# Rearranged slots in the maxima's loop of a graph and mixture-of-experts kernel

## The chip, the cores and the metric

The kernel runs on one core of a Trainium2 chip. The metric is device time in microseconds (us) of one execution; lower is better. The core has TensorE (PE in the profile, with its weight loads as PEld), VectorE (DVE), ScalarE (ACT), GpSimd (POOL) and the queue of SyncE (SP), and 16 DMA engines. Each engine takes its instructions in the order in which the program wrote them. Engines wait for each other by semaphores.

## The reference

The input is x (8 graphs, 1024 nodes, 128 features) and adj (8 x 1024 x 1024, 0 or 1, density 1/64). Cut to what matters:

```
n = layernorm(x)
for each node i:
    idx   = the first 25 neighbours j of i (adj[i, j] != 0), by rising j
    agg   = max over idx of n[j];  if degree(i) <= 25: agg = max(agg, 0)
x1 = x + relu(concat(n, agg) @ W + b)
m  = layernorm(x1)
logits = m @ gate_w + gate_b           # 16 experts
top 2 experts of each node, softmax of their two logits as weights
moe = sum of weight * (relu(m @ w1[e] + b1[e]) @ w2[e] + b2[e])
out = x1 + (layernorm(m + moe) * gamma + beta)
```

## The kernel before, in words

The change is in `maxima_and_tokens`. It handles 8192 nodes as 16 groups of 512 (groups 0 to 15, two per graph). The maxima of a group come from matmuls: an edge matrix in float16 (`edge`, made from the adjacency by `edges`, L1176) is numbered within runs of 128 source nodes by a matmul (`code_run`, L790, copied out by ScalarE, L1006), VectorE makes from it one 0/1 mask per rank (`build_mask`, L1222), and a matmul with the parts of n (high and low float16) and a mask picks one neighbour of each node. Six ranks in each of eight runs are picked. Part of the picks come in pairs of `unit_ps` banks, each read by one VectorE maximum (`use`, L1242), part as a running maximum inside PSUM (`chain`, L814 to L825, with a ReLU by ScalarE, L1051, between the steps).

The loop goes by slots. A group has 11 slots, so slot number `now` is group times 11 plus u; the text writes 9.3 for slot 3 of group 9. In a slot TensorE does one step of the chain for both banks (8 matmuls of 512 columns), one unit (4 such matmuls; 16 in slot 10), and up to one matmul of `code_run` and what else the slot functions put there. There are two unit banks: a unit's matmuls wait until the maximum two units back has been taken (semaphore `unit_used`). So TensorE can be about two units ahead of VectorE and no more.

Side work hangs on the same slots, and the slot functions (`degrees_slot`, `flags_slot`, `place_slot` and so on) give for each piece the slot in which each engine does it:

- **degrees**: 32 one-column matmuls into `misc_ps` (`count_degrees`, L799), copied by `keep_degrees` (L1230) one slot later at that slot's start.
- **heavy rows**: a row with more than 25 neighbours, or with more than the ranks hold, is done again by a gather. For four groups at a time (pair p, p = 0 to 3: groups 4p to 4p+3) `flag_heavy` (ten small VectorE instructions, L1270 to L1281) marks them, `place_heavy` (L862) numbers them, `read_places` (L1285 to L1287) reads these numbers, `choose` (16 compares, L1295) builds a selection, `number_heavy` (L871) and `name_rows` (L1304 to L1306) turn it into row numbers, GpSimd fetches those adjacency rows (`rows_of_heavy`, L696), `score_heavy` (L1311) waits for that transfer, four MAX8 (L1314) with three replacements between (L1317) find the first 25 neighbours, GpSimd gathers these (`gather_heavy`, L710, 25 indirect DMAs), VectorE reduces them (`reduce_heavy`, L1331, and `split_heavy`, L1336 to L1338), TensorE spreads the result over the nodes (`spread_heavy`, L893, L894) and VectorE writes it into the maxima (`mend`, L1346). Two transposes (`turn_heavy`, L878, and `mark_heavy`, L885) are four steps each.
- **tokens**: group q goes through the dense steps five groups later: `lin` (L914 to L919, waits for `mended`), `make_x1` (L1367), layer norm, `logits` (L934), `find_top` (L1399 to L1408), `choose_experts` ("pick", L1413 to L1427), `spots` (L942 to L946, which waits for what "pick" made), `make_slots` (L1431 to L1444) and eight scatter DMAs by GpSimd (L723).

`misc_ps` is one PSUM bank that degrees, place, number, turn, mark, logits and spot take in turn. Each user waits for the reader of the user before it (`await_misc`), in the order of the slots. This is why a late reader on VectorE holds up TensorE. After group 15 the dense steps of the last five groups run with nothing beside them ("the tail"), then the experts' matmuls and the results.

## Time and profile before

| what | us |
|---|---|
| median of 3 runs (range) | 1070.74 (1070.56 to 1071.88) |
| the profiled execution's own time | 1074.33 |
| its span | 1072.2 |
| TensorE busy | 838.4 (78%) |
| VectorE busy | 786.8 (73%) |
| ScalarE busy | 557.7 (52%) |
| GpSimd busy | 402.9 (38%) |

The groups' loop fills the span from about 28 to 685, the tail lasts to about 785, and the experts and the results the rest. The page's slices of the span show TensorE at seven to nine tenths of busy time in its slices 2 to 25, at its full clock in nearly all, with VectorE at six to nine tenths beside it. Busy time of TensorE is that of pipelined matmuls whose ends are modelled: a 512-column matmul lasts 0.38 us in a row and the next starts 0.22 us after it.

### The profile page before, as it was taken

The page shows a single profiled execution, that of the slowest core. Times are in us where ns is not written, and L with a number is a line of the kernel's source. Part 1 is how long each engine was busy: PE and PEld are TensorE (multiplying, and loading weights), DVE is VectorE, ACT ScalarE, POOL GpSimd, SP SyncE. Part 2 cuts the span into 40 slices and gives each one's busy share as a digit, 9 for nine tenths or more (in the row PEclk, how much of TensorE's full clock was granted, in tenths as well). Part 3 has the DMA queues.
Part 4 walks back from the last instruction along what each step waited for, and adds up shares of the span by engine and source line. Part 5 has one row for each costly group of instructions (what it writes and reads, how often), then busy time and mean ns, then how long its engine had stood idle before and what let it go on. Part 6 is the DMA issues. An engine that isn't in the chain of part 4 may idle for free. (4 is left out here: it accounts for less than half of the span.)

```text
span 1072.2 us, 17159 instructions
## 1 busy us (share of the span) xinstructions
PE 838.4 (78%) x4909; PEld 481.2 (45%) x4909; DVE 786.8 (73%) x2008; ACT 557.7 (52%) x1273; POOL 402.9 (38%) x386
## 2 busy tenths in 40 slices
PE   4888889979899979899998878866108888888452
PEld 1333334434435435345444343545108877877110
DVE  4567689877698887798877977654816777766398
ACT  5464644744655744755763435432106555555386
POOL 0000000630012684303376024765726777777100
PEclk9899999989999989999998999856559999999697
DMA  6453122322112322221231011551213333332573
GB/s 211 141 162 113 60 99 79 96 64 79 60 62 87 100 84 67 77 101 60 77 83 42 4 37 28 134 160 41 83 32 94 105 103 102 105 100 88 168 214 104
DMA packets 97120, 99.36 MB, mean 93 GB/s; under 512 B 12857, under 2 KB 71362, under 8 KB 96898
## 3 DMA queue, kind: packets, MB, share of 16 engines
q1 hardware_dynamic: 81682, 70.22, 22.3%
q0 software_dynamic: 12480, 26.63, 7.8%
q10 hardware_dynamic: 2864, 1.39, 0.5%
q8 instruction: 42, 0.69, 0.3%
q14 instruction: 52, 0.43, 0.1%
HBM read 70.72 MB, written 27.48 MB: 92 GB/s over the span
## 5 line engine op out<-in xcount | busy, mean ns | idle before, releaser
L1242 DVE TENSOR_TENSOR best<-unit_ps,best 128x1024 f32<-128x1024 f32 x144 | 175.8, 1221 | 107.5 <-PE unit_ps L856 104.6
L1051 ACT ACTIVATE chain_ps<-chain_ps 128x512 f32<-128x512 f32 x288 | 163.4, 582 | 147.1 <-PE chain_ps L825 146.3
L723 POOL DMA_INDIRECT rows_in<-token_rows,slot x128 | 138.0, 1078 | 136.6 <-DVE slot L1444 100.0
L855 PE MATMUL unit_ps<-shared,parts 128*128 128x512 f16 x448 | 173.9, 388 | 8.6 <-DVE best L1242 5.7
L856 PE MATMUL unit_ps<-shared,parts 128*128 128x512 f16 x448 | 173.3, 387 | 0.0
L710 POOL DMA_INDIRECT heavy_got<-scaled_table,heavy_nbr x100 | 115.8, 1158 | 147.3 <-DVE heavy_nbr L1323 118.0
L1927 POOL DMA_INDIRECT chosen_rows<-o_sb,target x144 | 144.4, 1003 | 67.5 <-DVE o_sb L2034 34.0
L814 PE MATMUL chain_ps<-shared,parts 128*128 128x512 f16 x320 | 126.8, 396 | 10.7 <-ACT chain_ps L1051 9.6
L815 PE MATMUL chain_ps<-shared,parts 128*128 128x512 f16 x320 | 126.5, 395 | 0.0
L1992 ACT ACTIVATE hT<-h_ps,params_at 128x128 f32<-128x128 f32 x288 | 82.4, 369 | 71.8 <-PE h_ps L1953 71.8
L1006 ACT CAST shared<-rank_ps 128x512 f16<-128x512 f32 x120 | 70.9, 591 | 90.3 <-PE rank_ps L790 88.2
L1222 DVE TENSOR_SCALAR shared<-shared 128x4096 f16<-128x4096 f16 x96 | 117.0, 1230 | 0.6 <-ACT shared L1000 0.6
L823 PE MATMUL chain_ps<-shared,parts 128*128 128x512 f16 x288 | 113.7, 395 | 0.0
L825 PE MATMUL chain_ps<-shared,parts 128*128 128x512 f16 x288 | 113.5, 394 | 0.0
L2012 DVE COPY params_at<-shared 128x643 f32 x144 | 74.1, 516 | 37.1 <-issue 18.2
L1953 PE MATMUL h_ps<-xT,params_at 128*128 128x128 f32 x576 | 81.9, 286 | 19.2 <-issue 12.4
L696 POOL DMA_INDIRECT heavy_got<-in_adj,heavy_adj_row x4 | 4.0, 1007 | 242.0 <-DVE heavy_adj_row L1306 241.7
L1953 PEld LDWEIGHTS h_ps<-xT,params_at 128*128 128x128 f32 x576 | 71.0, 194 | 31.8 <-issue 25.3
L1963 PE MATMUL o_ps<-params_at,hT 128*128 128x128 f32 x576 | 76.2, 275 | 0.3 <-ACT hT L1992 0.3
L855 PEld LDWEIGHTS unit_ps<-shared,parts 128*128 128x128 f16 x448 | 44.8, 100 | 65.0 <-issue 8.4
L1963 PEld LDWEIGHTS o_ps<-params_at,hT 128*128 128x128 f32 x576 | 70.1, 192 | 0.5 <-ACT hT L1992 0.5
L856 PEld LDWEIGHTS unit_ps<-shared,parts 128*128 128x128 f16 x448 | 44.7, 100 | 54.9 <-issue 4.7
(183 smaller groups left out, 1319.6 us busy)
## 6 DMA issues: line engine op xcount, KB each, us to landing
adj_sb<-in_adj_t SPq DMA_DIRECT2D x31, 1024.0 KB, 5.3
x_in<-rows_in SPq DMA_DIRECT2D x144, 65.0 KB
got<-chosen_rows SPq DMA_DIRECT2D x31, 256.0 KB, 3.2
scaled_table<-n_next SPq DMA_DIRECT2D x8, 512.0 KB, 3.2
out<-y SPq DMA_DIRECT2D x16, 256.0 KB, 2.2
chosen_rows<-o_sb,target POOLq DMA_INDIRECT x144, 2.3
rows_in<-token_rows,slot POOLq DMA_INDIRECT x128, 2.4
shared<-in_L_ffn_w SPq DMA_DIRECT2D x1, 2048.0 KB, 10.1
```

The source lines that it names most:

```text
L710: pool.indirect_dma_start(out=got[:, k, :], out_offset=None, in_=tables[pair].rearrange("b r c -> (b r) c"), in_offset=bass.IndirectOffset ...
L723: pool.indirect_dma_start(out=rows_in, in_=m_all[:, q * GT + a, :], in_offset=None, out_offset=bass.IndirectOffsetOnAxis(ap=slot[:, q % SL ...
L814: t_.matmul(dst, parts[:, h, HI, run, :], m, start=(s == 0), stop=False, skip_group_check=True)
L815: ins = t_.matmul(dst, parts[:, h, LO, run, :], m, start=False, stop=(s == STEPS), skip_group_check=True)
L855: t_.matmul(dst, parts[:, h, HI, run, :], m, start=(run == runs[0]), stop=False)
L856: ins = t_.matmul(dst, parts[:, h, LO, run, :], m, start=False, stop=(run == runs[-1]))
L1051: s_.activation(chain_ps[:, bank, :], chain_ps[:, bank, :], ACT.Relu).then_inc(relued, 1)
L1222: v.tensor_scalar(mask[:, rank % MASK_RING, :, :], code[:, q % CODE_RING, :, :], HIT + rank + 1, None, ALU.is_equal).then_inc(mask_made, 1)
L1242: v.tensor_tensor(mine, unit_ps[n % 2][:], mine, ALU.max).then_inc(unit_used, 1)
L1927: pool.indirect_dma_start(out=chosen_rows, in_=o_sb[:, slot, u, :], in_offset=None, out_offset=bass.IndirectOffsetOnAxis(ap=target[:, slot ...
L1953: ins = t.matmul(h_ps[k % 2][:, f, u, :], at[:, k % AT_RING, u, W1_AT + f * P:W1_AT + (f + 1) * P], xT[:, k % 2, u, :], start=True, stop=True)
L1963: ins = t.matmul(o_ps[k % 2][:, u, :], hT[:, k % 2, f, u, :], at[:, k % AT_RING, u, W2_AT + f * C:W2_AT + (f + 1) * C], start=(f == 0), st ...
```

## The change

Nothing is computed differently. Pieces of the side work move between slots, and `read_places` moves from the end to the start of its slot on VectorE. For pairs 0 to 2 (pair 3 keeps its own slots):

- degrees from slot 4 to slot 1 of a group, their copy from 5 to 2;
- flags of pair 0 from 2.1 to 2.0, of pairs 1 and 2 from 6.1 and 10.1 to 5.3 and 9.3;
- place from x.3 to x.2, its reading from the end of x.4 to the start of x.3, the 16 compares from 5, 5 and 6 in slots 4, 5 and 7 to 4 each in slots 3, 4, 6 and 7;
- number from x.8 to x.9, `name_rows` and the fetch of the adjacency rows from x.9 to x.10;
- the first MAX8 from slot 1 to 2 and the last with the start of the gather from slot 1 to 0;
- turns and marks (marks of pair 3 too) from slots 3, 5, 7, 8 to 3, 6, 8, 9;
- the reduction from slots 1 and 3 to 3 and 4, its split from 3 to 4, the mending halves from 4 and 6 to 5 and 7;
- `spots`, `make_slots` and the scatters of groups 0 to 8 two slots later (x.2 and x.3 to x.4 and x.5).

```
         def degrees_slot(t):
...
-            return (t - RANKED_AHEAD) * UNITS + 4
+            return (t - RANKED_AHEAD) * UNITS + 1
...
         def flags_slot(p):
-            return heavy_slot(p, 1, 7) if p == LAST else heavy_slot(p, 2, 1)
+            return heavy_slot(p, 1, 7) if p == LAST else heavy_slot(p, 2, 0) if p == 0 else heavy_slot(p, 1, 3)
...
         def place_slot(p):
-            return heavy_slot(p, 1, 8) if p == LAST else heavy_slot(p, 2, 3)
+            return heavy_slot(p, 1, 8) if p == LAST else heavy_slot(p, 2, 2)
...
         def number_slot(p):
-            return heavy_slot(p, 2, 3 if p == LAST else 8)
+            return heavy_slot(p, 2, 3 if p == LAST else 9)
...
         def reduce_slot(p, part):
...
-            return heavy_slot(p, 5, 1 if part < 2 else 3)
+            return heavy_slot(p, 5, 3 if part < 2 else 4)
...
+                for p in range(PAIRS):
+                    if now == read_slot(p):
+                        read_places(p)
                 for step, run_step in (("x1", make_x1), ("keep_logits", keep_logits), ("slots", make_slots)):
```

The token steps' table changes with it (spot 18 to 20, slots 19 to 21), and one line more in `token_slot` keeps group 9's spot and slots where they were. By that line the numbers of the changed kernel are one higher in all the functions behind it.

**Degrees, place and spot on TensorE, group 10.** Before, from the end of 10.2 to 10.4 (L942 to L946 are the spots, L862 place, L799 degrees, L855 a unit, L903 a transpose of the token steps, L790 a code matmul):

```order
L790 MATMUL rank_ps<-edge,cnt 128x512 [waits code_read]
L942 MATMUL misc_ps<-both,cnt 128x64 [waits run_ready,both_ready,logits_kept]
...
L946 MATMUL misc_ps<-run,cnt 128x64
...
L790 MATMUL rank_ps<-edge,cnt 128x512 [waits code_read]
L862 MATMUL misc_ps<-heavy,cnt 128x16 [waits heavy_flags_made,spot_read]
...
L855 MATMUL unit_ps<-shared,parts 128x512 [waits mask_made,unit_used]
...
L799 MATMUL misc_ps<-cnt,edge 128x1 [waits heavy_place_read]
L799 MATMUL misc_ps<-cnt,edge 128x1 x31
L903 MATMUL rank_ps<-const,n_grp 128x128 [waits n_taken,code_read]
```

and now, from 10.1 to 10.4, with the same names one line lower (L800 degrees, L863 place, L943 to L947 spots):

```order
L791 MATMUL rank_ps<-edge,cnt 128x512 [waits code_read]
L800 MATMUL misc_ps<-cnt,edge 128x1 [waits logits_kept]
L800 MATMUL misc_ps<-cnt,edge 128x1 x31
...
L791 MATMUL rank_ps<-edge,cnt 128x512 [waits code_read]
L863 MATMUL misc_ps<-heavy,cnt 128x16 [waits heavy_flags_made,degrees_kept]
...
L791 MATMUL rank_ps<-edge,cnt 128x512 [waits code_read]
...
L856 MATMUL unit_ps<-shared,parts 128x512 [waits mask_made,unit_used]
...
L904 MATMUL rank_ps<-const,n_grp 128x128 [waits n_taken,code_read]
L943 MATMUL misc_ps<-both,cnt 128x64 [waits run_ready,both_ready,heavy_place_read]
...
L947 MATMUL misc_ps<-run,cnt 128x64
```

Degrees come ahead of place, so place no longer stands between them, and the spots stand two slots later, behind the transpose.

**Naming and scoring the heavy rows on VectorE, 6.9 to 7.2.** L1304 to L1306 name the rows, L1176 is an edge matrix, L1247 to L1255 close the group's maxima, L1222 are masks, L1399 and L1413 start "top" and "pick", L1311 scores, L1314 is a MAX8. Before:

```order
L1176 TENSOR_SCALAR edge<-adj_sb 128x2048 [waits adj_in1]
L1304 TENSOR_SCALAR heavy_second<-misc_ps 128x1 [waits heavy_adj_in,heavy_numbered]
L1306 TENSOR_SCALAR heavy_adj_row<-misc_ps,const 128x1
...
L1247 TENSOR_TENSOR best<-chain_ps,best 128x1024 [waits unit_used,chain_done]
L1242 TENSOR_TENSOR best<-unit_ps,best 128x1024 [waits unit_used,unit_done]
...
L1222 TENSOR_SCALAR shared<-shared 128x4096 [waits code_read,chain_done]
L1222 TENSOR_SCALAR shared<-shared 128x4096 [waits code_read,unit_done]
L1399 MAX top<-logit 128x8 [waits logits_kept]
...
L1311 SCALAR_TENSOR_TENSOR heavy_score<-heavy_got,heavy_pri 128x1024 [waits heavy_adj_in]
L1314 MAX heavy_top<-heavy_score 128x8 [waits heavy_steps]
L1413 COPY token_rows<-pickf 128x4 [waits lin_done,pick_steps,heavy_steps]
```

and now (L1305 to L1307 name, L1312 scores, L1231 copies the degrees, L1315 is the MAX8):

```order
L1248 TENSOR_TENSOR best<-chain_ps,best 128x1024 [waits unit_used,chain_done]
L1243 TENSOR_TENSOR best<-unit_ps,best 128x1024 [waits unit_used,unit_done]
...
L1223 TENSOR_SCALAR shared<-shared 128x4096 [waits code_read,chain_done]
L1305 TENSOR_SCALAR heavy_second<-misc_ps 128x1 [waits heavy_adj_in,heavy_numbered]
L1307 TENSOR_SCALAR heavy_adj_row<-misc_ps,const 128x1
L1223 TENSOR_SCALAR shared<-shared 128x4096 [waits code_read,unit_done]
L1400 MAX top<-logit 128x8 [waits logits_kept]
...
L1312 SCALAR_TENSOR_TENSOR heavy_score<-heavy_got,heavy_pri 128x1024 [waits heavy_adj_in]
...
L1231 COPY degrees<-misc_ps 128x32 [waits degrees_counted]
L1243 TENSOR_TENSOR best<-unit_ps,best 128x1024 [waits first_kept,unit_done]
L1223 TENSOR_SCALAR shared<-shared 128x4096 [waits code_read,mask_used]
L1315 MAX heavy_top<-heavy_score 128x8
```

The names stand behind the closing of the group and one of two masks, one mask and "top" ahead of the scoring that waits for their transfer; the MAX8 has gone behind the next unit's maximum.

**Reducing the gathered rows on VectorE, 13.1 to 13.5.** L1331 are the steps of the reduction, L1338 ends the split, L1346 mends, L1242 is a unit's maximum, L1444 ends `make_slots`. Before:

```order
L1331 TENSOR_TENSOR heavy_got<-heavy_got 128x1536 [waits heavy_gathered]
L1331 TENSOR_TENSOR heavy_got<-heavy_got 128x768 [waits heavy_steps]
...
L1423 TENSOR_REDUCE group_sum<-both 128x16 [waits both_ready]
...
L1242 TENSOR_TENSOR best<-unit_ps,best 128x1024 [waits first_kept,unit_done]
L1222 TENSOR_SCALAR shared<-shared 128x4096 [waits code_read,mask_used]
...
L1444 CAST slot<-spotf 128x8 [waits scattered2,spot_steps]
L1242 TENSOR_TENSOR best<-unit_ps,best 128x1024 [waits first_kept,unit_done]
L1331 TENSOR_TENSOR heavy_got<-heavy_got 128x384
...
L1338 TENSOR_TENSOR heavy_parts<-heavy_most,heavy_parts 128x128 [waits heavy_steps]
L1242 TENSOR_TENSOR best<-unit_ps,best 128x1024 [waits unit_used,unit_done]
...
L1346 COPY_PREDICATED token_rows<-heavy_chosen_T,unit_ps 128x2x512 [waits agg_made,heavy_columns_kept,unit_done]
```

and now (L1332, L1339, L1347, L1243, and L1231 the degrees' copy):

```order
L1424 TENSOR_REDUCE group_sum<-both 128x16 [waits both_ready]
...
L1231 COPY degrees<-misc_ps 128x32 [waits degrees_counted]
L1243 TENSOR_TENSOR best<-unit_ps,best 128x1024 [waits first_kept,unit_done]
L1223 TENSOR_SCALAR shared<-shared 128x4096 [waits code_read,mask_used]
L1243 TENSOR_TENSOR best<-unit_ps,best 128x1024 [waits first_kept,unit_done]
L1332 TENSOR_TENSOR heavy_got<-heavy_got 128x1536 [waits heavy_gathered]
L1332 TENSOR_TENSOR heavy_got<-heavy_got 128x768 [waits heavy_steps]
L1243 TENSOR_TENSOR best<-unit_ps,best 128x1024 [waits unit_used,unit_done,heavy_steps]
L1223 TENSOR_SCALAR shared<-shared 128x4096 [waits code_read,mask_used]
L1332 TENSOR_TENSOR heavy_got<-heavy_got 128x384
...
L1339 TENSOR_TENSOR heavy_parts<-heavy_most,heavy_parts 128x128 [waits heavy_steps]
...
L1347 COPY_PREDICATED token_rows<-heavy_chosen_T,unit_ps 128x2x512 [waits agg_made,heavy_columns_kept,unit_done]
```

The wide steps stand behind two units' maxima and next to the narrow ones, with only a maximum and a mask between.

## Rows read from the trace of the kernel before

In the windows the columns are the stretch, its length, the busy us (and instructions) of PE, PEld, DVE, ACT and POOL, the granted clock, the DMA share and GB/s; a stretch goes from the start of the maximum of slot 10 to that of the next group. In the timelines they are start, length, engine, line, instruction, count and the idle time before.

**Rows 1.** Windows, groups 2, 3, 5, 6, 7, 9, 10, 13, 14

```profile
104.40:149.40 45.00, 36.54 (x196) 16.08 (x196) 32.84 (x75) 24.07 (x43) 0.84 (x1) 0.92 0.21 66
149.40:183.00 33.60, 32.49 (x189) 15.14 (x188) 31.45 (x32) 18.89 (x33) 0.27 (x1) 1.00 0.22 76
217.30:262.90 45.60, 39.04 (x201) 18.46 (x200) 33.55 (x55) 18.58 (x35) 7.64 (x7) 0.89 0.19 61
262.90:304.70 41.80, 37.72 (x225) 18.96 (x224) 31.53 (x66) 26.26 (x51) 0.92 (x1) 0.96 0.20 63
304.70:346.00 41.30, 38.67 (x229) 19.46 (x228) 37.03 (x67) 22.81 (x45) 9.27 (x9) 0.96 0.23 76
384.90:431.10 46.20, 39.25 (x217) 19.27 (x215) 36.89 (x79) 20.72 (x41) 25.61 (x21) 0.93 0.26 79
431.10:474.20 43.10, 38.12 (x231) 18.91 (x230) 34.49 (x90) 26.57 (x51) 9.55 (x9) 0.96 0.23 75
554.00:600.00 46.00, 38.69 (x219) 19.14 (x218) 36.48 (x82) 20.62 (x42) 23.74 (x22) 0.93 0.12 34
600.00:646.40 46.40, 37.24 (x206) 18.15 (x204) 36.63 (x79) 18.14 (x35) 9.81 (x9) 0.96 0.08 23
```

**Rows 2.** Waits of TensorE from 104 to 685: sum, times, longest

```profile
PE misc_ps L942 <- issue: 23.5, 9, 6.1
...
PE misc_ps L799 <- DVE heavy_place L1287: 5.6, 2, 2.8
...
PE unit_ps L893 <- DVE heavy_parts L1338: 2.5, 2, 2.3
PE misc_ps L871 <- DVE heavy_chosen_T L1295: 2.5, 1, 2.5
PE misc_ps L862 <- DVE degrees L1230: 1.4, 1, 1.4
```

**Rows 3.** Timeline of TensorE in 9.2 and 9.3: start, length, instruction, idle before

```profile
398.55 0.21 PE L942 MATMUL misc_ps<-both,cnt 128*128 128x64 f16 x1 [6.05 <-issue]
...
398.72 0.61 PE L814 MATMUL chain_ps<-shared,parts 128*128 128x512 f16 x1
...
402.11 0.63 PE L855 MATMUL unit_ps<-shared,parts 128*128 128x512 f16 x1
...
403.74 0.38 PE L814 MATMUL chain_ps<-shared,parts 128*128 128x512 f16 x1
...
404.38 0.38 PE L825 MATMUL chain_ps<-shared,parts 128*128 128x512 f16 x1
```

**Rows 4.** Timeline of VectorE in 9.1 to 9.4

```profile
395.00 2.75 DVE L1331 TENSOR_TENSOR heavy_got<-heavy_got 128x1536 f32<-128x1536 f32 x2 [2.58 <-DMA heavy_got<-scaled_table,heavy_nbr]
...
404.86 1.33 DVE L1331 TENSOR_TENSOR heavy_got<-heavy_got 128x384 f32<-128x384 f32 x3
...
407.05 1.22 DVE L1242 TENSOR_TENSOR best<-unit_ps,best 128x1024 f32<-128x1024 f32 x1
```

**Rows 5.** Timeline of VectorE: first and last of ten flag instructions, 6.1

```profile
268.27 0.28 DVE L1270 TENSOR_REDUCE total<-degrees 128x16 f32<-128x128 f32 x1
...
270.17 0.17 DVE L1281 TENSOR_TENSOR heavy_before<-heavy_upto,heavy 128x16 f16<-128x16 f16 x1
```

**Rows 6.** Timeline of VectorE and GpSimd: names, fetch, masks, scoring, 6.9 to 7.1

```profile
302.72 0.21 DVE L1306 TENSOR_SCALAR heavy_adj_row<-misc_ps,const 128x1 int32<-128x1 f32 x1
...
303.78 0.94 POOL L696 DMA_INDIRECT heavy_got<-in_adj,heavy_adj_row  x1 [77.01 <-DVE heavy_adj_row L1306]
...
307.85 2.35 DVE L1222 TENSOR_SCALAR shared<-shared 128x4096 f16<-128x4096 f16 x2
...
311.42 1.22 DVE L1311 SCALAR_TENSOR_TENSOR heavy_score<-heavy_got,heavy_pri 128x1024 f16<-128x1024 int32 x1
```

**Rows 7.** The fetch of adjacency rows (L696), from issue to landing

```profile
DMA to landing us min/median/max: 4.3/5.2/5.6
```

**Rows 8.** Timeline of VectorE: the scoring of pair 3 in 14.6

```profile
629.53 1.22 DVE L1311 SCALAR_TENSOR_TENSOR heavy_score<-heavy_got,heavy_pri 128x1024 f16<-128x1024 int32 x1 [5.42 <-DMA heavy_got<-in_adj,heavy_adj_row]
```

More of the change, by code:

```diff
@@ L112 @@
 TOKEN_STEPS = {"n": -3, "turn_n": -2, "lin": 0, "x1": 1, "stats": 1, "std": 2, "scale": 3, "m": 4,
[L113 removed]
+               "turn_m": 10, "logits": 11, "keep_logits": 12, "top": 16, "pick": 17, "spot": 20, "slots": 21}
 TOKEN_STEPS_LATE = {"n": -3, "turn_n": -2, "lin": 0, "x1": 1, "stats": 1, "std": 1, "scale": 2, "m": 2,
```

18 lines of the change are left out of this document (8 added, 10 removed).

## Prediction

> **What bounds the kernel now.** I read the windows of the groups first, then the waits of TensorE in the loop, then the timelines around the longest of them. A group without trouble is bounded by TensorE: the slots of a middle group hold about 140 matmuls of 512 columns, and four of them start 0.64 us / 3 = 0.215 us apart [rows 3], which gives 30.2 us; degrees, transposes, lin and logits bring it to about 36, and the waits for ScalarE around slots 0 and 1 to 37 or 37.5. The windows are longer: 45.6, 41.8, 41.3, 46.2, 43.1, 46.0 and 46.4 us in groups 5, 6, 7, 9, 10, 13 and 14, with VectorE busy for 31.5 to 37.0 us in each [rows 1]. So both engines are nearly full, TensorE a little more, and the missing 4 to 9 us of a group are places at which TensorE stands because a piece of VectorE's side work is in front of what it waits for.
>
> The waits name these places [rows 2]. The spots (L942) wait 23.5 us in nine groups, longest 6.1; the profile calls their releaser "issue", but they wait for what "pick" made: in 9.2 they start at 398.55, and on VectorE "pick" stood behind a reduction of 2.75 us that began at 395.00, having itself waited 2.58 us for its gather [rows 3, 4]. Degrees (L799) wait 2.8 us in groups 6 and 10 for the reading of the places, number (L871) 2.5 us and place (L862) 1.4 us in group 2, and the spread of pair 0 (L893) 2.3 us. A long wait costs more than itself: after the 6.05 us one the granted clock is the lower level, 1.2 GHz, and eight chain matmuls take from 398.72 to 402.11, 3.39 us where they take 1.73 at 2.4 GHz; by 403.74 the pitch is 0.215 again [rows 3]. That is 1.7 us for the chain and some 0.5 for the unit behind it.
>
> **The change part by part.** I walk one group after the other, slot by slot, with each engine's durations: 2.81 us of TensorE for a slot (13 matmuls), 4.5 for slot 10, 0.8 for degrees, 2.2 for lin; on VectorE 1.15 us for a maximum or a mask back to back (two masks are 2.35 [rows 6]), 1.25 for a MAX8, a replacement, the scoring or "top", 2.75 for the two wide reduction steps, 2.2 for the narrow ones with the split (404.86 to 407.05) [rows 4], 2.1 for the flags (from 268.27 to 270.17 + 0.17) [rows 5]. TensorE may be two units ahead. Time is counted from the start of the maximum of slot 10 to the next one, as the windows are.
>
> - **Spots two slots later (groups 7 to 15).** "Pick" in x.1 is done long before x.4, so the 23.5 us of waits and the low clock behind the six of them above 2 us go. What hides them now: nothing, they are free if VectorE keeps up.
> - **Degrees to slot 1, place and reading ahead of them.** In groups 6 and 10 the flags are gone from slot 1, place finds the degrees copied at the start of slot 2, its reading stands at the start of slot 3, before VectorE waits for the unit. The 2.81 us wait and 1.1 us of low clock go, and in group 10 also a spot wait of 1.1. Group 6: -4.2; group 10: -5.4. VectorE has 3.0 and 4.2 us in slots 4 and 6 against 3.3 and 5.4 of TensorE, so nothing comes instead.
> - **Group 2.** Place no longer waits for the copy of degrees (1.4 us and 1.8 of low clock), and number in 2.9 finds the compares of 2.7 done (2.5 and 1.7). Walked through: unit 10 ends 7.0 us earlier. -7.0.
> - **Names to slot 10, scoring left in slot 1 (pairs 0 to 2).** This is the edit that costs. In 6.9 the last name started at 302.72, GpSimd issued at 303.78, and the scoring came at 311.42 [rows 6], 7.6 us later, so the fetch, 5.2 us in the middle of four [rows 7], was hidden. Now the names end some 4.9 us after the maximum of slot 10 began. Behind them stand one mask (1.15) and "top" (1.3; for pair 0 the mask alone). The data are there 0.9 + 5.2 = 6.1 us after the names: VectorE stands 3.6 us in 7.1 and 11.1 and 4.9 us in 3.1. Behind the waiting scoring are queued pick, the degrees' copy and the maximum of slot 2; for these wait the turn of slot 3 (misc_ps) and unit 4. In groups 7 and 11 TensorE gives 1.2 us at the turn, 0.5 at the second turn and 1.4 behind lin, which takes all that the spot (2.3 + 1.6) gave: 0 and -0.3. Group 3 had no spot and its VectorE is full (31.45 of 33.60 [rows 1]): the walk ends at 37.2 us for 33.6. +3.6.
> - **Reduction to slots 3 and 4, spread to 5 and 7.** The gather is landed before 13 us past slot 10, at which the reduction now comes, so VectorE's waits for it (three, the one of pair 1 is 2.58 us [rows 4]) go and the maximum of slot 2 is no longer behind them. But now 2.75 us, in 5.3 and 9.3 with 2.1 us of flags behind them, and 2.2 us in slot 4 stand ahead of the spread on TensorE in slot 5, which waits for the split. The walk for group 9: reduction at 397.8, flags done 402.7, split done 407.2; TensorE is at the spread at 401.8. It stands 5.4 us and runs the next 3 us at the low clock. Of the 8.2 us that the spot gave, 1.2 are left. Group 5: the same, -0.7. Group 13, with no flags in it, stands 2.7 us, and loses 1.2 at place of pair 3 behind the later mending: -2.2.
> - **Group 14.** Pair 3's fetch waited for the scatter that was ahead of it, and its scoring 5.42 us for the fetch [rows 8]. The scatter is now behind the fetch. Against it, the spots in 14.4 now stand behind number 3 in misc_ps and wait for its reader, the names, at the end of VectorE's 14.4: 3.6 us and a low clock. Net -3.0.
> - **Group 15.** The spot's 2.2 us and 1.7 of low clock go, VectorE has no masks or edges left to make and follows: -3.9.
> - **Groups 4, 8 and 12.** Turn, mark and MAX8 moves shift equal work within a slot or two: -1.0 together. The tail, the experts and the results are untouched and follow the loop's end; the scatters that start two slots later end before the tail needs GpSimd.
>
> The Trainium skill has a rule against the price of the scoring: "DMA: Bandwidth & Descriptors", section "Anatomy of one DMA — SWDGE (gpsimd) path", puts a DMA of GpSimd at about 2.0 us plus its bytes over 436 GB/s. For these 512 KB that would be 3.2 us, an estimate; the trace does not agree, it has 4.3 at least and 5.2 in the middle [rows 7]. By the rule the three stands would be 2 us shorter each and the sum up to 6 us larger.
>
> Sum: -7.0 + 3.6 - 0.7 - 4.2 + 0 - 1.2 - 5.4 - 0.3 - 2.2 - 3.0 - 3.9 - 1.0 = -25.3 us. Against the profiled execution, 1074.33 us, that is 1049.0; it ran 3.6 us above the median of 1070.74, and against the median it is 1045.4.
>
> Bounds: each new stand can be nearly nothing (the fetch at 4.3 and VectorE earlier than I have it) or twice as long. The three at the scoring are worth 0 to +8 us of the sum, the three at the spread 0 to +12 with their low clock. I take my walk's values, in the middle.
>
> **The rivals.**
> 1. *The waits only move.* VectorE has 37 us of work in the windows of groups 7 and 9 [rows 1] and gets the flags in 5.3 and 9.3. If it becomes the bound in every group with heavy work, groups 6, 9, 10, 13, 14 and 15 keep a fifth of their 19.9 us: -25.3 + 15.9 = -9.4, 1061. For it: both engines are within 2 or 3 us of each other. Against it: over four groups VectorE has about 36.3 us a group, TensorE 37.3.
> 2. *More than I count.* The new stands are hidden (fetch early, the split ready before TensorE is there): to -25.3 come up to 4 us in group 3, 3 in 5, 4 in 9, 2 in 13, 3 in 7 and 11: about -40, 1031. Against it: the order of instructions fixes that the split is behind 7 us of work.
> 3. *Slower, by the clock.* The stands at the spread are 5.4 us, and the low clock follows such a wait. If it then held to the end of groups 5, 9 and 13 and not for 5 us as in [rows 3], some 20 us of TensorE work a group would run at half speed: 3 x 12 = 36 us more, 1081. It decides from about 8.5 us of loss a group. Against it: the clock came back within 5 us after 6.05 us of standing [rows 3], and the windows of groups 5, 9 and 13 have 0.89, 0.93 and 0.93 [rows 1].
> 4. *No effect*: the orders differ, so only by cancelling.
>
> **How the numbers follow.** My walk 0.60 (its own range 1036 to 1055), rival 1 0.21, rival 2 0.10, rival 3 0.06, no effect 0.03. The predicted time is 1045 us, of the likeliest. The range leaves out rival 3 and the ends of the others: 1031 to 1062. What a measurement can tell from no change is 0.2%, 2 us. Faster 0.90, same 0.04, slower 0.06.
>
> **What would show it.** The spots have no wait above 0.5 us in groups 7 to 13, and a wait of 2 to 4 us in 14.4. Degrees (L800) and number wait for nothing in groups 2, 6 and 10; groups 6 and 10 are near 37.6 us. VectorE's scoring waits for its transfer three times, 3 to 5 us each, and group 3 is longer than 33.6. The spread (L894) waits for the split in 5.5, 9.5 and 13.5, 5, 5 and 3 us, and the reduction's waits for the gather are gone. Wrong would make it: scoring waits of 1 us or less, or no wait at the spread (too little forecast), or groups 6 and 10 above 41 us (too much).

## The result and the profile after

The changed kernel takes 1041.12 us in the median of 4 runs (1036.67 to 1042.87), the kernel before 1071.31 (1070.56 to 1073.14): ratio 0.9709, 95% interval 0.9674 to 0.9745, about 30 us faster. Run again beside the last experiments it had 1041.25 us and 0.9712 (0.9683 to 0.9742). The forecast was 1045 us. The profiled execution's own time is 1039.87 us, its span 1037.7.

The windows of the same nine groups, cut as in [rows 1], from the maximum of slot 10 to the next one (stretch: length, then busy time of TensorE, its weight loads, VectorE, ScalarE, GpSimd; granted clock, DMA share, GB/s):

```profile
102.65:140.02 37.37, 32.84 (x195) 15.21 (x195) 32.29 (x72) 24.18 (x43) 0.00 (x0) 1.00 0.24 76
140.02:176.19 36.17, 34.46 (x194) 15.33 (x192) 31.63 (x35) 19.30 (x34) 1.15 (x1) 1.00 0.22 71
210.52:254.37 43.85, 37.14 (x202) 17.70 (x201) 35.17 (x64) 18.82 (x35) 9.52 (x8) 0.92 0.21 62
254.37:291.50 37.13, 36.20 (x225) 18.56 (x224) 29.34 (x53) 25.84 (x51) 0.00 (x0) 1.00 0.24 75
291.50:332.42 40.92, 36.95 (x227) 18.97 (x226) 37.05 (x69) 23.05 (x44) 10.69 (x9) 1.00 0.23 73
370.78:415.55 44.77, 38.72 (x218) 19.37 (x216) 38.41 (x89) 20.89 (x41) 25.36 (x20) 0.92 0.28 81
415.55:452.82 37.27, 36.34 (x230) 18.66 (x229) 32.35 (x77) 25.94 (x51) 9.21 (x8) 1.00 0.30 89
531.53:574.27 42.74, 38.35 (x219) 19.27 (x218) 35.99 (x82) 20.79 (x42) 24.01 (x21) 0.96 0.12 34
574.27:617.38 43.11, 36.99 (x206) 18.35 (x204) 36.63 (x78) 18.29 (x36) 9.96 (x9) 0.96 0.08 25
```

Groups 2, 6 and 10 are now about as long as a group without trouble (37.37, 37.13, 37.27). Group 3 has become longer. Groups 5, 9, 13 and 14 are a little shorter and still the longest. The profile's waits of TensorE from 95 to 655 say what is left (sum, times, longest):

```profile
PE unit_ps L894 <- DVE heavy_parts L1339: 14.6, 3, 6.4
PE rank_ps L791 <- ACT shared L1007: 8.3, 15, 1.8
PE misc_ps L943 <- DVE heavy_adj_row L1307: 3.0, 1, 3.0
```

The spots' 23.5 us, the degrees' 5.6 and number's 2.5 of [rows 2] are gone. (The second line, the numbering of the runs that waits for ScalarE, is the same in both kernels.) In their place TensorE now waits at the spread (L894), three times, for the split (L1339), and at one spot, in 14.4. Such a stretch, in which TensorE has nothing that it may start, is called a stand below. The spread in 9.5 shows the price, and what a stand does to the matmuls behind it (start, length, instruction, idle before):

```profile
387.07 0.38 PE L857 MATMUL unit_ps<-shared,parts 128*128 128x512 f16 x1
392.93 0.58 PE L894 MATMUL unit_ps<-heavy_chosen,heavy_parts 128*128 128x512 f16 x1 [5.48 <-DVE heavy_parts L1339]
393.31 0.63 PE L895 MATMUL unit_ps<-heavy_chosen,heavy_parts 128*128 128x512 f16 x1
...
396.29 0.57 PE L824 MATMUL chain_ps<-shared,parts 128*128 128x512 f16 x1
396.69 0.38 PE L826 MATMUL chain_ps<-shared,parts 128*128 128x512 f16 x1
```

and VectorE over the same time:

```profile
383.49 2.74 DVE L1332 TENSOR_TENSOR heavy_got<-heavy_got 128x1536 f32<-128x1536 f32 x2
386.26 0.29 DVE L1271 TENSOR_REDUCE total<-degrees 128x16 f32<-128x128 f32 x1
...
388.18 0.17 DVE L1282 TENSOR_TENSOR heavy_before<-heavy_upto,heavy 128x16 f16<-128x16 f16 x1
388.26 1.22 DVE L1243 TENSOR_TENSOR best<-unit_ps,best 128x1024 f32<-128x1024 f32 x1
389.40 1.22 DVE L1223 TENSOR_SCALAR shared<-shared 128x4096 f16<-128x4096 f16 x1
390.53 1.34 DVE L1332 TENSOR_TENSOR heavy_got<-heavy_got 128x384 f32<-128x384 f32 x3
...
392.49 0.29 DVE L1339 TENSOR_TENSOR heavy_parts<-heavy_most,heavy_parts 128x128 f16<-128x128 f32 x1
```

TensorE had its last matmul issued at 387.07. VectorE went from the wide reduction over the flags, a maximum, a mask and the narrow reduction to the split without a pause, 9.3 us, and TensorE stood 5.48 of them. Behind the stand its matmuls run at the lower of the two clock levels, 1.2 GHz (0.63 us each), and at 2.4 GHz (0.38 us) from 396.69 on.

VectorE's own waits for a DMA in 95 to 655 are two kinds. The scoring waits three times for its fetch; the gather waited for three times before ([rows 4] has one) is waited for once, in 5.3:

```profile
DVE heavy_score L1312 <- DMA heavy_got<-in_adj,heavy_adj_row: 10.2, 3, 4.2
DVE heavy_got L1332 <- DMA heavy_got<-scaled_table,heavy_nbr: 1.6, 1, 1.6
```

Where the time went, profile against profile (us; a start to the maximum of slot 10 of group 0, a loop to the same of group 15, a tail to the end of the span):

| | before | after | difference |
|---|---|---|---|
| start | 63.50 | 61.75 | -1.75 |
| loop | 621.25 | 590.28 | -30.97 |
| tail | 387.45 | 385.67 | -1.78 |

Start and tail are not the change's. Over the fourteen profiles of this study the start lies between 59.95 and 63.96 us and the tail between 385.1 and 390.25, in no relation to the kernel. The loop is another matter: the changed kernel in its second profile had 590.81. So from here on the group is the unit of comparison. The kernel before has one profile only, and its loop holds at least 1.5 us of low clock that are not in every execution: see group 2 under the first experiment.

One gain of the loop is in none of the waits above. Before, the chain in slot 1 of groups 4, 6, 8, 10 and 12 waited 0.87 us for ScalarE's step (0.41 in group 3). The degrees now stand in that gap and the wait is gone. In 6.1, before:

```profile
268.26 0.39 PE L814 MATMUL chain_ps<-shared,parts 128*128 128x512 f16 x1 [0.87 <-ACT chain_ps L1051]
```

and now:

```profile
258.73 0.94 PE L800 MATMUL misc_ps<-cnt,edge 128*128 128x1 f16 x32
259.76 0.39 PE L815 MATMUL chain_ps<-shared,parts 128*128 128x512 f16 x1
```

So in these groups the degrees' 0.94 us of matmuls cost next to nothing.

### The profile page after: what moved, and what is told of

It is laid out like the page before. It is cut to its first block and busy times, and to the rows that moved or that the text cites. A ratio compares the mean times of both kernels' runs of the same rounds, so it can differ in the third digit from the quotient of the medians.

```text
span 1037.7 us, 17159 instructions
## 1 busy us (share of the span) xinstructions
PE 822.4 (79%) x4909; PEld 476.4 (46%) x4909; DVE 785.1 (76%) x2008; ACT 558.1 (54%) x1273; POOL 408.3 (39%) x386
## 5 line engine op out<-in xcount | busy, mean ns | idle before, releaser
L1243 DVE TENSOR_TENSOR best<-unit_ps,best 128x1024 f32<-128x1024 f32 x144 | 175.4, 1219 | 82.1 <-PE unit_ps L857 81.1
L1052 ACT ACTIVATE chain_ps<-chain_ps 128x512 f32<-128x512 f32 x288 | 163.2, 580 | 114.7 <-PE chain_ps L826 114.0
L724 POOL DMA_INDIRECT rows_in<-token_rows,slot x128 | 142.1, 1110 | 112.8 <-DVE slot L1445 76.0
L815 PE MATMUL chain_ps<-shared,parts 128*128 128x512 f16 x320 | 123.8, 387 | 5.0 <-DVE best L1248 2.9
L816 PE MATMUL chain_ps<-shared,parts 128*128 128x512 f16 x320 | 123.5, 386 | 0.0
L824 PE MATMUL chain_ps<-shared,parts 128*128 128x512 f16 x288 | 110.9, 385 | 0.0
L826 PE MATMUL chain_ps<-shared,parts 128*128 128x512 f16 x288 | 110.6, 384 | 0.0
```

The source lines that it names most:

```text
L724: pool.indirect_dma_start(out=rows_in, in_=m_all[:, q * GT + a, :], in_offset=None, out_offset=bass.IndirectOffsetOnAxis(ap=slot[:, q % SL ...
L815: t_.matmul(dst, parts[:, h, HI, run, :], m, start=(s == 0), stop=False, skip_group_check=True)
L816: ins = t_.matmul(dst, parts[:, h, LO, run, :], m, start=False, stop=(s == STEPS), skip_group_check=True)
L1052: s_.activation(chain_ps[:, bank, :], chain_ps[:, bank, :], ACT.Relu).then_inc(relued, 1)
L1243: v.tensor_tensor(mine, unit_ps[n % 2][:], mine, ALU.max).then_inc(unit_used, 1)
```

## The experiments

Each table line is a group's window in us, cut as above; groups that a run left alone are not shown. Whole times are medians, ratios are against the kernel before on the same chip, with a 95% interval.

### The spots alone

The kernel before, with this edit:

```
-  "pick": 17, "spot": 18, "slots": 19}
+  "pick": 17, "spot": 20, "slots": 21}
...
-  return (q + 5) * UNITS + 6 + TOKEN_STEPS[step]
+  sooner = 2 if q == TOKEN_SETTLED - 1 and step in ("spot", "slots") else 0
+  return (q + 5) * UNITS + 6 + TOKEN_STEPS[step] - sooner
```

> Only the tokens' spots and slots stand two slots later (with the exception for the tokens of group 9); all else is the kernel before. Theory A (a stand of TensorE costs its own length and the low clock behind it, and is gone when what it waits for is early): the 23.5 us of spot waits go, with some 1 to 1.7 us of low clock behind each of the six above 2 us; what degrees and places wait for in groups 2, 6 and 10 stays. That is 20 to 28 us, so about 1047 us against 1071. Theory B (VectorE is as full as TensorE, so a stand taken away comes back at the next thing that needs VectorE): a third of it, about 1063 us, and the waits of units and spreads in groups 9, 13 and 15 grow by what the spots lose.

Measured: 1071.24 us, ratio 0.9997 (0.9978 to 1.0016). Neither theory. The loop is 2.6 us shorter, which the whole time does not tell from nothing. Of these 2.6 us, 1.5 are in group 2 (44.98 to 43.47, its mean granted clock 0.92 to 0.96), which this edit does not reach: the first spot is in 7.2. So the edit itself gave about 1.1 us. Groups 14 and 15 gained 5.0 and 3.8 us (in 14 with a clock of 1.00, which it does not have in every run), groups 10 and 13 1.2 and 2.0, and groups 7, 8, 11 and 12 lost 2.6, 3.1, 2.2 and 2.7. The waits of TensorE in its loop name the reason:

```profile
PE misc_ps L943 <- DVE degrees L1231: 13.9, 6, 4.6
```

The spot in x.4 now follows the degrees of x.4, both write `misc_ps`, and VectorE copies the degrees only at the start of x.5, behind its maximum and mask of x.4. In 8.4:

```profile
357.77 0.94 PE L800 MATMUL misc_ps<-cnt,edge 128*128 128x1 f16 x32
361.25 0.24 PE L943 MATMUL misc_ps<-both,cnt 128*128 128x64 f16 x1 [1.94 <-DVE degrees L1231]
361.45 0.61 PE L815 MATMUL chain_ps<-shared,parts 128*128 128x512 f16 x1
```

The copy stands at 361.02 on VectorE. In groups 14 and 15 there are no degrees left to count, and there the move gave what it should.

### Spots and degrees

The same, and the degrees with their copy in slots 1 and 2:

```
-            return (t - RANKED_AHEAD) * UNITS + 4
+            return (t - RANKED_AHEAD) * UNITS + 1
```

> The kernel before with the spots and slots two slots later, as in the run with the spots alone, and the degrees in slot 1 in place of 4; flags, place, reading, names, scoring, reduction and mending stay. Theory A (the spots' move alone gave nothing because a spot in x.4 follows the degrees of x.4 in the same bank and waits for their copy in x.5): with the degrees out of the way, groups 7, 8, 11 and 12 (43.90, 42.02, 43.67, 41.01 us with the spots alone) come to 39 to 41 us, groups 6 and 10 also lose what degrees waited behind the reading of the places, 3 to 4 us each: about 16 us faster than the spots alone, 1055. Theory B (spots are not on the path; the gain of the full change is in the heavy rows' work): 1068 or above.

Measured: 1047.31 us, ratio 0.9757 (0.9720 to 0.9793). Theory A, and 8 us more than it asked for. Changing one number turned the losses of groups 7, 8, 11 and 12 into gains:

| group | before | spots alone | spots and degrees | changed |
|---|---|---|---|---|
| 2 | 44.98 | 43.47 | 44.93 | 37.37 |
| 3 | 33.61 | 33.61 | 32.61 | 36.17 |
| 4 | 34.27 | 34.30 | 33.21 | 34.33 |
| 5 | 45.61 | 45.61 | 47.91 | 43.85 |
| 6 | 41.85 | 41.87 | 37.13 | 37.13 |
| 7 | 41.26 | 43.90 | 38.95 | 40.92 |
| 8 | 38.92 | 42.02 | 38.55 | 38.36 |
| 9 | 46.20 | 46.42 | 47.04 | 44.77 |
| 10 | 43.06 | 41.91 | 39.21 | 37.27 |
| 11 | 41.47 | 43.67 | 38.92 | 40.72 |
| 12 | 38.34 | 41.01 | 37.99 | 37.99 |
| 13 | 46.02 | 44.00 | 45.54 | 42.74 |
| 14 | 46.41 | 41.42 | 41.42 | 43.11 |
| 15 | 38.35 | 34.52 | 34.65 | 34.65 |
| loop | 621.25 | 618.62 | 598.96 | 590.28 |

Two moves make 22.3 of the 31 us of the loop, and in groups 7 and 11 they beat the full change. (In group 14 they beat it by 1.7 us of clock, see the last section.) Group 5 lost 2.3 us, about what groups 3 and 4 gained: VectorE reached the reduction of pair 0 sooner and waited there 7.68 us for its gather, where it was 5.35 before.

### Places alone, and all but the spots

Two cuts through the rest. The kernel before with degrees, flags, place and reading in their new slots (and `read_places` at the start of the slot, as in the change):

```
-  return (t - RANKED_AHEAD) * UNITS + 4                                        (degrees)
+  return (t - RANKED_AHEAD) * UNITS + 1
-  ... else heavy_slot(p, 2, 1)                                                 (flags)
+  ... else heavy_slot(p, 2, 0) if p == 0 else heavy_slot(p, 1, 3)
-  ... else heavy_slot(p, 2, 3)                                                 (place)
+  ... else heavy_slot(p, 2, 2)
```

> The kernel before with degrees, flags, place and its reading in their new slots and new order on VectorE; spots, names, fetch, scoring, reduction, spread and mending stay. Theory A: groups 2, 6 and 10 gain about 7, 4 and 4 us; in groups 5 and 9 the flags (2.1 us) now stand between the two halves of the reduction, ahead of the spread in slot 4, which then stands 2 us longer each time, so 4 us are given back: about 11 us faster than before, 1060 us. Theory B (the waits only move): 1068 us.

Measured: 1064.03 us, ratio 0.9922 (0.9899 to 0.9946); loop 609.22, 12 us shorter. Group 2 gained 5.3, 3 gained 1.0, 6 gained 4.7, 9 1.5 and 10 1.7 us; group 5 lost 2.6. Theory A. The loop has the 11 us that it asked for; of the whole time it is 4 us short, since the ratio makes only 8.4 us, and one profile each does not say where the difference lies. The parts are not A's: group 10 gave 1.7 where 4 were expected, and group 9 gained where 2 were to be lost. What the spots wait for has changed its name (waits of TensorE in the loop):

```profile
PE misc_ps L942 <- DVE degrees L1230: 16.8, 6, 4.8
...
PE misc_ps L942 <- DVE heavy_place L1287: 2.5, 1, 2.5
```

With the degrees in x.1, the spot in x.2 stands right behind them in the bank, as the spot in x.4 did behind the degrees of x.4; in 10.2 it stands behind place. Either move alone puts the spot next to the degrees, only both together keep them apart. And the changed kernel with the spots put back:

```
-  "pick": 17, "spot": 20, "slots": 21}
+  "pick": 17, "spot": 18, "slots": 19}
...
-  sooner = 2 if q == TOKEN_SETTLED - 1 and step in ("spot", "slots") else 0
-  return (q + 5) * UNITS + 6 + TOKEN_STEPS[step] - sooner
+  return (q + 5) * UNITS + 6 + TOKEN_STEPS[step]
```

> The changed kernel with the tokens' spots and slots back where they were. Theory A: groups 2, 6 and 10 keep their gain (7.6, 4.7 and about 4.5 us), group 3 its loss (2.6). In groups 9 and 13 the reduction no longer stands ahead of pick, so the spots' waits of 6 us there become short even so, and the stand is at the spread; in groups 7 and 11 the spot in slot 2 waits behind a scoring that waits for its fetch, 3 to 5 us each. Sum about 15 us faster than before, 1056 us. Theory B (the spots' move is where most of the gain is, independent of the rest): 1065 us or above.

Measured: 1061.95 us, ratio 0.9897 (0.9874 to 0.9920); loop 610.65. Between the theories; A was 6 us too hopeful. The spots still wait, 11.3 us in five groups for the copy of the degrees, 2.5 in 10.2 for the places and 4.7 in groups 14 and 15, and the stands at the spread are 7.7, 5.5 and 3.0 us. So the spots' move is worth 2.6 us of loop added to the kernel before (1.5 of them the clock's in group 2), and 20.4 added to all the rest. The parts do not add: spots alone 2.6 and all but the spots 10.6 make 13.2, together they make 31.0.

### The scoring one slot later

```
-  return heavy_slot(p, 2, 6) if p == LAST else heavy_slot(p, 3, 1)
+  return heavy_slot(p, 2, 6) if p == LAST else heavy_slot(p, 3, 2)
```

> The changed kernel with the scoring of pairs 0 to 2 one slot later, in 3.2, 7.2 and 11.2, behind the maximum of that slot. Theory A (a scoring that waits for its fetch holds up the maximum behind it): the three waits, 10.2 us in the changed kernel's trace, shrink to under 1 us each, group 3 comes back to about 34 us, groups 7 and 11 lose 2 to 3 us each: about 7 us faster than the changed kernel, 1034 us. Theory B (what the waiting VectorE holds up is not on the path, TensorE being two units ahead): no change, 1041 us.

Measured: 1034.43 us, ratio 0.9632 (0.9600 to 0.9665). Theory A. Its waits for the fetch are gone, and groups 3, 7 and 11:

```profile
141.34:175.73 34.39, 33.65 (x194) 15.68 (x192) 31.62 (x34) 19.21 (x34) 1.15 (x1) 1.00 0.23 75
290.91:328.68 37.77, 36.76 (x227) 18.99 (x226) 37.05 (x70) 22.96 (x44) 10.68 (x9) 1.00 0.26 79
448.88:486.63 37.75, 36.76 (x227) 19.04 (x226) 36.96 (x69) 22.95 (x44) 10.72 (x9) 1.00 0.25 77
```

1.8, 3.1 and 3.0 us shorter. In group 7 VectorE is busy for 37.05 us in 40.92 and for 37.05 us in 37.77: the 3 us were not the price of its load but of the place at which it waited.

### The names back in slot 9

The other way to the same distance, the changed kernel with:

```
-  return heavy_slot(p, 2, 3 if a < 4 else 4 if a < 8 else 6 if a < 12 else 7)  (compares)
+  return heavy_slot(p, 2, 4 if a < 5 else 5 if a < 10 else 7)
-  return heavy_slot(p, 2, 3 if p == LAST else 9)                               (number)
+  return heavy_slot(p, 2, 3 if p == LAST else 8)
```

> The changed kernel with the compares of pairs 0 to 2 in slots 4, 5 and 7, number in 8 and names in 9, as in the kernel before; the scoring stays in slot 1. Theory A (the scoring's wait is only the distance between the names and the scoring): the fetch is under way 4 to 5 us earlier and the three waits go as they did with the late scoring; groups 3, 7 and 11 come to 34.4, 37.8 and 37.8 us (36.17, 40.92, 40.72 in the changed kernel), but group 2 gets back a wait of number for the compares, 2.5 us and the low clock behind it, and comes to 39.7 as in the run with the places alone: 5 us faster than the changed kernel by the rest, 2 us given back, about 1036. Theory B (the scoring's wait costs because VectorE is full, and the compares one slot later fill slot 5 and 7 again): 1041 or above.

Measured: 1036.21 us, ratio 0.9651 (0.9612 to 0.9691). Theory A. Groups 3, 7, 11 have 32.70, 37.43 and 37.24 us, less than with the late scoring; group 2 has 41.42, 4.1 more than the changed kernel and 1.7 more than expected, with number's wait back (2.2 us) and the low clock behind it. Group 4 is 1.3 us shorter and group 5 1.7 longer (45.58), with a stand of 7.7 us at its spread. So the loop is 5.7 us shorter, against 11.3 for the late scoring, which keeps group 2 at 37.36. (3.1 us of the 11.3, in groups 13 and 14, are the clock's, see the last section, and no doing of the edit.)

### The flags behind the split, and the old spread

The changed kernel with:

```
-  ... else heavy_slot(p, 2, 0) if p == 0 else heavy_slot(p, 1, 3)              (flags)
+  ... else heavy_slot(p, 2, 0) if p == 0 else heavy_slot(p, 1, 6)
```

> The changed kernel with the heavy rows' flags of pairs 1 and 2 in 5.6 and 9.6 in place of 5.3 and 9.3, behind the split instead of ahead of it. Theory A (what stands ahead of the split on VectorE sets how long TensorE stands at the spread): the stands in 5.5 and 9.5, 6.4 and 5.5 us in the changed kernel's trace, become 2.1 us shorter, groups 5 and 9 (43.85 and 44.77 us) come to about 41.7 and 42.6, group 13 (42.74) stays: 4 to 5 us faster than the changed kernel, 1036.5. Theory B (VectorE bounds these groups, so where its 2.1 us of work stand is all one): 1041, group times unchanged.

Measured: 1036.57 us, ratio 0.9664 (0.9626 to 0.9702). The time is theory A's, and half of it by accident: of the 5.1 us of the loop 3.2 are groups 13 and 14, where the clock did something else (last section). Group 9 went from 44.77 to 42.53, the 2.1 us of the flags. Groups 4 and 5 together did not move, 78.13 us for 78.18, and that takes two causes. Group 4 ended 1.3 us sooner, at a clock of 1.00 for 0.95, but the reduction in 5.3 still began when the gather was there, 162.4 us after slot 10 of group 0 (162.3 in the changed kernel): its wait grew from 1.6 to 2.8. Behind the reduction the split did come 1.9 us sooner, by the flags. The clock took that back: after the stand the 512-column matmuls last about 0.6 us for 5.9 us, from 233.78 to 239.71, where it is 2.8 us in the changed kernel. By an estimate from their pitch, 0.427 us for 0.215, the 3.1 us more of low clock cost 1.5 us. Then, in the changed kernel, reduction, split, spread and mending back in their old slots:

```
-            return heavy_slot(p, 5, 3 if part < 2 else 4)
+            return heavy_slot(p, 5, 1 if part < 2 else 3)
-        return END + 4 if p == LAST else heavy_slot(p, 5, 4)
+        return END + 4 if p == LAST else heavy_slot(p, 5, 3)
-            return END + 5 + half if p == LAST else heavy_slot(p, 5, 5 + 2 * half)
+            return END + 5 + half if p == LAST else heavy_slot(p, 5, 4 + 2 * half)
```

> The changed kernel with reduction, split, spread and mending of pairs 0 to 2 back in slots 1, 3, 4 and 6; the flags stay ahead of the second half of the reduction in x.3. Theory A (the price is in the flags ahead of the split; the reduction's move is no loss): group 5 comes to 48.2 us as in the run with the places alone, 4.4 more than in the changed kernel, group 9 stays near 44.7, group 13 loses a wait for the gather and comes to 44: 5 us slower than the changed kernel, 1046. Theory B (the later split is what makes TensorE stand at the spread): groups 5, 9 and 13 lose 3 us each, 1032.

Measured: 1048.63 us, ratio 0.9775 (0.9738 to 0.9812). Theory A, 2 us beyond it: group 5 46.82, 9 45.45, 13 44.98; VectorE waits 9.6 us for three gathers again, with the maximum behind them. The loop is 5.6 us longer, so the reduction's move is worth that much, in spite of the stands at the spread.

### Three together

```
-            return heavy_slot(p, 5, 3 if part < 2 else 4)
+            return heavy_slot(p, 5, 2 if part < 2 else 3)
-        return END + 4 if p == LAST else heavy_slot(p, 5, 4)
+        return END + 4 if p == LAST else heavy_slot(p, 5, 3)
```

with the late scoring and the late flags of above:

> The changed kernel with the scoring of pairs 0 to 2 one slot later, the flags of pairs 1 and 2 in 5.6 and 9.6, and the reduction in slots 2 and 3 with the split in 3 (spread and mending stay in 5 and 7). The split then comes at least 5 us earlier in 5 and 9, 2.8 in 13. Theory A: the stands at the spread are under 1 us; groups 5, 9 and 13 (43.8, 44.6 and 41.4 us with the late scoring alone) come to about 39.5, 40 and 39.5: 10 us faster than the kernel with the late scoring alone, 1024. Theory B (VectorE is the bound of these groups): at most 3 us faster than that kernel, 1031 or above.

Measured: 1027.87 us, ratio 0.9582 (0.9556 to 0.9609). Between the theories, 4 us short of A. Group 9 came to 41.53, 13 to 40.22, but group 5 stayed at 44.13 where 39.5 was expected. Nor are the stands at the spread under 1 us: TensorE waits there 2.0 us in 5.5 and 2.3 in 9.5, now for a maximum of VectorE and no longer for the split. VectorE in 5.2:

```profile
222.77 2.75 DVE L1332 TENSOR_TENSOR heavy_got<-heavy_got 128x1536 f32<-128x1536 f32 x2 [3.97 <-DMA heavy_got<-scaled_table,heavy_nbr]
```

The reduction was ready 4 us early and waited. Wherever VectorE has the reduction, it cannot begin before the gathers of pair 0 are there, and behind it TensorE stood 3.2 us at a unit and 2.0 at the spread. The group's window:

```profile
207.99:252.12 44.13, 38.48 (x202) 17.80 (x201) 35.15 (x64) 18.81 (x35) 10.46 (x9) 0.92 0.21 65
```

### The gather of pair 0 earlier

The same, and the last MAX8 of pair 0 with the names of the neighbours behind it in 3.9:

```
-  ..., heavy_slot(p, 3, 7), heavy_slot(p, 4, 0))[r]
+  ..., heavy_slot(p, 3, 7), heavy_slot(p, 3, 9) if p == 0 else heavy_slot(p, 4, 0))[r]
```

> The kernel with late scoring, late flags and early reduction, and the last MAX8 of pair 0, with the names of its neighbours behind it, in 3.9 in place of 4.0; so GpSimd starts its 25 gathers of pair 0 some 6 us earlier. Theory A (group 5 is bound by these gathers: GpSimd issues them 1.25 us apart, over 30 us, and the reduction in 5.2 still waited 4.0 us for the last one): the wait goes, group 5 comes from 44.13 to 39.5 us, group 3 grows by 1 us for the MAX8: 3 to 4 us faster than that kernel, 1024. Theory B (group 5 is bound by VectorE's own work): group 5 stays above 43, 1028.

Measured: 1024.19 us, ratio 0.9559 (0.9529 to 0.9589), the fastest of all. GpSimd's first gather of pair 0 was at 182.84 with three together, 120.5 us after slot 10 of group 0; here it is 114.0 us after it:

```profile
174.36 0.96 POOL L711 DMA_INDIRECT heavy_got<-scaled_table,heavy_nbr  x1 [28.87 <-DVE heavy_nbr L1324]
175.62 0.95 POOL L711 DMA_INDIRECT heavy_got<-scaled_table,heavy_nbr  x1 [0.30 <-issue]
...
209.30 1.49 POOL L711 DMA_INDIRECT heavy_got<-scaled_table,heavy_nbr  x1 [0.30 <-issue]
```

From the first to the last of the 25 issues GpSimd takes 34.9 us, 1.25 us apart or more (37.1 with three together, so the last issue comes 8.7 us sooner), and the reduction in 5.2 waits for nothing. The windows of groups 3 and 5:

```profile
138.64:174.50 35.86, 33.64 (x194) 15.67 (x192) 33.06 (x37) 19.22 (x34) 1.29 (x2) 1.00 0.25 79
207.50:246.65 39.15, 36.03 (x202) 17.38 (x201) 34.94 (x64) 18.81 (x35) 2.68 (x3) 1.00 0.20 63
```

Group 5 is 5.0 us shorter, group 3 1.5 longer: theory A. The group's clock is now 1.00, where it was 0.92: about 2 of the 5.0 us are the low clock that lasted 4.1 us behind the stands and is gone with them (an estimate, half of 4.1). The intervals of this run and of three together overlap; that it is faster rests on group 5 and on the loop, 572.10 for 575.17. It is 17 us below the changed kernel run on the same chip (1041.25) and 47 below the kernel before.

### One spot too many

The same, and the spot of the tokens of group 7 in 14.2 in place of 14.4:

```
-  sooner = 2 if q == TOKEN_SETTLED - 1 and step in ("spot", "slots") else 0
+  sooner = 2 if q in (7, TOKEN_SETTLED - 1) and step in ("spot", "slots") else 0
```

> The kernel with the early gather of pair 0, and the spot of the tokens of group 7 in 14.2 with its slots in 14.3 in place of 14.4 and 14.5. Theory A (the spot in 14.4 waits 3.0 us only for the names of pair 3, which hold the bank after number): the spot in 14.2 finds pick done, number waits under 1 us for the slots, group 14 comes from 42.8 or 41.4 to about 38.5: 3 us faster than the early gather, 1021. Theory B (one bank, one order: what the spot no longer waits, number waits, and names and the fetch of pair 3 come later by it): no change, 1024.

Measured: 1026.76 us, ratio 0.9581 (0.9551 to 0.9610), 2.6 us more. Theory B, and worse than it: group 14 has 46.40 us for 43.06. The spot gained next to nothing, it waits 2.5 us for "pick" in 14.2 where it waited 3.0 in 14.4. Spots and slots in front of number and names put eight scatters in front of the fetch of pair 3 in GpSimd's queue:

```profile
568.57 0.96 POOL L724 DMA_INDIRECT rows_in<-token_rows,slot  x1 [23.23 <-DVE slot L1445]
...
577.94 0.96 POOL L724 DMA_INDIRECT rows_in<-token_rows,slot  x1 [0.31 <-issue]
579.21 1.67 POOL L697 DMA_INDIRECT heavy_got<-in_adj,heavy_adj_row  x1 [0.30 <-issue]
```

The names were ready at 573.90 + 0.21, the fetch was issued 5.1 us after them, and the scoring waited 4.11 us. Without this edit the fetch was issued 0.87 us after the names and the scoring waited for nothing. It is what [rows 8] show of the kernel before, brought back.

### The changed kernel again

> The changed kernel itself, unaltered, beside the three others on one chip. Ratio to before 0.971 as measured, and in its trace every group of the loop within 0.1 us of the first profile, apart from groups in which the low clock begins at another moment (groups 4, 9, 13 and 14, up to 1.7 us each); start and tail may differ by 2 to 4 us. If group times differ more widely, the comparison of groups across the runs is not to be trusted.

Measured: 1041.25 us, ratio 0.9712 (0.9683 to 0.9742). Twelve of the fifteen groups are within 0.1 us of the first profile, groups 5, 9 and 3 within 0.32, 0.19 and 0.16, so the 0.1 was too tight there. Differences of a few tenths in these groups are not read as anything.

## Why the prediction came out

In whole time it missed by 4 us (1045.4 to 1041.1), inside its own range. The difference was to be -25.3 and was -30.2, median against median. The loop, -31.0, is what the terms were for:

| group | term | loop measured |
|---|---|---|
| 2 | -7.0 | -7.61 |
| 3 | +3.6 | +2.56 |
| 5 | -0.7 | -1.76 |
| 6 | -4.2 | -4.72 |
| 7 | 0 | -0.34 |
| 9 | -1.2 | -1.43 |
| 10 | -5.4 | -5.79 |
| 11 | -0.3 | -0.75 |
| 13 | -2.2 | -3.28 |
| 14 | -3.0 | -3.30 |
| 15 | -3.9 | -3.70 |
| 4, 8, 12 | -1.0 | -0.85 |

- **The spots.** The step "What hides them now: nothing, they are free if VectorE keeps up" held in the changed kernel (no spot of groups 7 to 13 waits), and left out its condition. They are free only because the degrees left x.4; without that the same move gives nothing (ratio 0.9997). The prediction counted the spots' waits as the spots' gain, and the bank's order made them the gain of two moves, 22.3 us, of which one alone has 2.6.
- **Degrees and places.** Right: no wait above 0.3 us for degrees, none for number; groups 6 and 10 at 37.13 and 37.27 for "near 37.6". In group 10 the two moves work only together: 41.36 with the places alone, 41.91 with the spots alone, 37.27 with both. The terms of groups 6 and 10 were more than the parts named for them, 3.9 and 5.0 us, and still too small: the chain's 0.87 us for ScalarE in slot 1, which the degrees now fill, is not among them. Group 2's -7.61 holds the 1.5 us of clock that the kernel before has in one profile and not in another.
- **Names and scoring.** Right as a mechanism: stands of 4.20 in 3.1, 3.01 in 7.1 and 3.02 in 11.1, for 4.9, 3.6 and 3.6. They cost 1.8, 3.1 and 3.0 us of groups 3, 7 and 11 (late scoring), and 1.2 + 0.5 + 1.4 = 3.1 was the walk's price in groups 7 and 11. Two sums are off. In groups 7 and 11 the 3.1 us do not take all of the spot's 3.9; by its own numbers -0.8 was left in each, for the 0 and -0.3 it wrote and the -0.34 and -0.75 measured. Group 3 was over-priced by 1.0 us: its stand was 0.7 shorter than forecast, and the degrees' move, not counted there, made it 1.0 shorter by itself (32.61 with spots and degrees, names unmoved); which share each has was not separated. The stands were shorter because the fetches were: 4.36, 4.61 and 4.58 us from issue to scoring, where the walk had 5.2. The Trainium skill ("DMA: Bandwidth & Descriptors", section "Anatomy of one DMA — SWDGE (gpsimd) path") puts a DMA of GpSimd at about 2.0 us plus its bytes over 436 GB/s, by an estimate 3.2 us for these 512 KB; the trace does not agree, it has 4.36 at the least.
- **Reduction and spread.** Stands of 6.43, 5.48 and 2.65 us for 5.4, 5.4 and 2.7. The step that VectorE's waits for the gather go failed in group 5, where 1.56 us are left, and the walk's split time in that group rested on it: what sets the start of its reduction is GpSimd's 25 gathers, as three together (no gain in the group) and the earlier gather (5.0 us) show. The flags' 2.1 us were a price in group 9; in group 5 moving them gained 1.9 us at the split, which the clock took back.
- **Groups 4, 8 and 12.** The sum is right, -0.85 for -1.0, but by luck: it was put down to turns, marks and MAX8, and with spots and degrees, where these keep their slots, groups 8 and 12 are already 0.37 and 0.35 us shorter, of the 0.56 and 0.35 of the full change. Group 4 gave nothing.
- **Group 14.** Right: the fetch in front of the scatters, and 3.0 us for 3.6 at the spot in 14.4. The order of the two on GpSimd was tested by the run with one spot too many, which turns it round and loses 3.3 us.
- **The clock behind a stand.** Each stand above 2 us was given a low clock. That is right for the long ones and open for group 13's 2.65 us (last section). The mis-sized terms that are left, 5 and 13 by 1.1 us each and 2 by 0.6, came out better, 5 and 13 with their stand in them; their granted clock rose from 0.89 to 0.92 and from 0.93 to 0.96, and how much of the tenths that is was not settled.
- **The level.** The sum was set against the median through a profile that ran 3.6 us above it; since start and tail differ by 4 and 5 us from run to run, that was the right way. Profile against profile the gain would read 34.5 us, 3.5 of them start and tail. The loop's 31.0 come from one profile of the kernel before, with 1.5 us of low clock in its group 2, so they are likely a little too many.

Rival 1 (the waits only move) was right in one experiment, the spots alone, and wrong for the full change. Rival 3 is out: after 5.48 us of standing the matmuls are back at 0.38 us at 396.69, 3.8 us after they began, and the windows of groups 5 and 9 have 0.92. (Its price did not follow from its words either: 20 us of work at half speed add 20 us, not 12.) Rival 2 asked for stands that are hidden; they were not, they were taken away afterwards, by other edits.

## What to carry to other kernels

Where several steps share one bank or one engine's queue, the slot of a step is no property of that step: before it is moved, read who is in front of it in that bank at the new place, and when that one's reader comes. Such moves do not add up, so test them in pairs. And for each stand that stays, follow the chain back past the engine that is named: in group 5 the name was VectorE's split, behind it stood some 37 us of GpSimd's issues, and starting them 6.5 us earlier gave, on top of late flags and an early reduction, the 5.0 us that these two had not. (The earlier gather by itself, in the changed kernel, was not run.)
